# The first batch's front of the second multi-head stage, issued between the dense units of the expert stage

## The chip, the core and the metric

The kernel runs on one core of a Trainium2 chip. A core has a matrix engine (PE, with its weight loads shown apart as PEld), a vector engine (DVE), a scalar engine (ACT), a general engine (POOL) and an engine that mostly issues DMA (SP). Each engine works through its own instructions in program order and waits on semaphores that the others raise. The metric is the device time of one execution in microseconds (us), the median over the runs of one kernel.

## The reference

Four layers on x of 4 batches, 128 channels and 750 positions, each after a layer norm and added to h (4 x 750 tokens of 256 channels, held as 24 tiles of 125 tokens):

```python
h = ewma(x) @ W.T + b                                   # and rotary attention, one head
h = h + attn(layernorm(h))
u = layernorm(h)
h = h + dense(u) + experts(u)                           # see below
qkv = layernorm(h) @ Wqkv                               # 16 heads of 16 channels
h = h + window_attention(rope(q), rope(k), v) @ Wout    # the last 128 positions
h = h + quantised_mlp(layernorm(h))
# dense(u):   hd = u + rmsnorm(causal_attention(u) @ wo);  hd + rmsnorm(silu(hd@w1) * (hd@w3) @ w2)
# experts(u): softmax(u@router), best 2 of 8, topw * (silu(u@ew1) * (u@ew3) @ ew2), summed, rmsnorm
```

## The kernel before

The program is a chain of stages on one core: `stage_tok_attn` (a), `stage_heads` with `local=False` (b: causal attention of the dense layer, and the routing), `stage_ffn` with `ffn_program` (c: dense and expert feed-forward), `stage_heads` with `local=True` (d: window attention) and `stage_quantised` (e). The letter stands in the names of the tiles: c_rows, d_part. Between two stages all engines meet at a barrier, and each stage takes its memory anew; h, the identity and a few tables stay.

*The expert stage (c).* The 3000 tokens are 6 chunks of 500. A chunk's dense work is 4 units, one for each 256 columns of the hidden 1024, so there are 24 units and chunk = n // 4. On PE a unit is a head (the two up projections, L160 to L162: float32 values as a high and a low part, so three matmuls for one) and a tail (the down projection, L1732 to L1734). Between them ACT makes the silu, DVE multiplies it in (L1955, here called the gating), ACT copies the high part of the product (g_hi), and DVE subtracts it to get the low part (g_lo, L1959). PE's order is head(n), tail(n - 1), head(n + 1), and so on. The first 8 units run at the stage's begin, then 54 tiles of rows sorted by expert, then units 8 to 23 one after the other. In these last units the expert results come back as well, in 12 groups of two tiles: POOL gathers the rows by indirect DMA (L1925, four for a group, six groups in flight by `GOT = 6`, though each tile has rows of its own in memory), and in unit 10 + g DVE mixes the two experts' rows of group g (the mix, L1983 and L1986), ACT sums their squares (L1844), POOL raises the variance to the power -1/2 (the root, L1913), and DVE scales (L2002, moe_finish) and adds the rows to h (L1942). At units with n % 4 == 2 the chunk before is finished in the same way: its variance, root (L1909), scaling (L1973) and four additions to h. DVE's order in such a unit:

```python
            for n in range(PRE_UNITS, UNITS):
                unit(n)
                if n % SL == 2 and n > PRE_UNITS + SL:
                    variance(n // SL - 1)
                    finish(n // SL - 1)
                if n in MOE_AT:
                    mix(MOE_AT[n])
                    moe_variance(MOE_AT[n])
                    moe_finish(MOE_AT[n])
```

*The window stage (d).* First a block prepares it: SP loads weights, masks and tables, DVE scales the weights of q, k and v (L851), ACT copies their high parts, DVE subtracts for the low ones, and POOL fills constants (three rows of ones of k_st at L863, v_ext after it) and clears the semaphores of stages past. Then the main block. Each engine has a function `step(t, kind, ...)`, and a class `Trips` gives all of them the same list of steps: each step has a time on a scale of groups of four heads, and what falls below zero for batch 0 (`trips.before`) runs first. The first 14 of these are the front of a batch: norm (statistics L1261, root L1192 on POOL, scaling L1272), three uT (transposes on PE, L939, with copies on ACT and subtractions on DVE for the two parts), four qk for q (a unit of 12 matmuls, L160 to L162, then two products with cos and sin on DVE, L1291), cut of q (POOL adds the products at L1201 and L1203; ACT and DVE cut the sum into three bfloat16 parts, L1109, L1311, L1313, the last by a subtraction on POOL, L1205), four qk for k, and cut of k. SP stores the parts to DRAM as stacks and loads them again in the layout of the scores, q_st and k_st (L886). The first scores are matmuls of L984. Batch t + 1's front runs inside batch t's loop; only batch 0's stands alone.

## Time and profile before

| | us |
|---|---|
| median of 3 runs (least to most) | 1911.55 (1911.25 to 1912.59) |
| the profiled execution in all | 1908.81 |
| its span | 1907.0 |

The mean granted clock of PE over the span is 0.868 of full speed. PE is busy for 1471.0 us of the span, DVE for 1140.2, ACT for 692.1, POOL for 309.2. The stages lie one behind the other in it; c ends and d begins near 1326 us.

### The profile page before, as it was taken

Reading aid. Unit: us, or ns where it says so; the run is one execution under the profiler, and the core shown is the slowest. Engines: PE = TensorE matmul, PEld = TensorE weight load, DVE = VectorE, ACT = ScalarE, POOL = GpSimd, SP = SyncE. Lnnn points to the kernel's source line nnn. Section 1 sums busy time; section 2 is a strip of 40 time slices with the busy share of each in tenths; the row PEclk is TensorE's granted clock in tenths of the full one; section 3 lists DMA queues with packets and bytes.
Section 4 is the critical chain, followed back from the end, with each engine's and each line's share of the span. In section 5 each row is a group of like instructions: output and inputs, shape, how many; then the busy total and the mean of one; then the engine's idle time right before and its main releaser. Section 6 shows DMA issues by size and latency. Waiting matters only on the chain. (4 is left out here: it accounts for less than half of the span.)

```text
span 1907.0 us, 32104 instructions
## 1 busy us (share of the span) xinstructions
PE 1471.0 (77%) x10886; PEld 1160.6 (61%) x10886; DVE 1140.2 (60%) x2529; ACT 692.1 (36%) x1404; POOL 309.2 (16%) x226
## 2 busy tenths in 40 slices
PE   1578784688978978887498998796268888889575
PEld 1467774455645646654387887685256766668435
DVE  2666643676676576673464443664566675767476
ACT  0122232254534434444354553332122423333275
POOL 1111003304004003200000004632302220200000
PEclk9688896798978978989699999898687988999878
DMA  2000003506117116110631333211256342230001
GB/s 94 1 1 1 0 1 99 156 14 192 27 36 201 28 34 194 58 33 2 212 122 64 101 102 85 80 33 41 86 121 191 84 125 74 85 99 16 3 0 65
DMA packets 102296, 141.11 MB, mean 74 GB/s; under 512 B 30285, under 2 KB 91062, under 8 KB 102134
## 3 DMA queue, kind: packets, MB, share of 16 engines
q1 hardware_dynamic: 86006, 120.79, 21.7%
q0 software_dynamic: 12672, 13.45, 2.6%
q10 hardware_dynamic: 3456, 4.77, 0.8%
q8 instruction: 94, 1.54, 0.3%
q14 instruction: 68, 0.56, 0.1%
HBM read 77.03 MB, written 61.27 MB: 73 GB/s over the span
## 5 line engine op out<-in xcount | busy, mean ns | idle before, releaser
L1162 ACT ACTIVATE b_probs<-b_ps 125x500 f32<-125x500 f32 (+1 forms) x352 | 187.2, 568 | 154.0 <-PE b_ps L1024 134.4
L1418 DVE TENSOR_REDUCE b_neg<-b_ps 125x1 f32<-125x500 f32 (+3 forms) x304 | 183.5, 644 | 74.5 <-PE b_ps L990 65.3
L984 PE MATMUL b_ps<-b_k_st,b_q_st 96*125 96x500 bf16 (+3 forms) x512 | 150.3, 338 | 46.8 <-DMA b_k_st<-scratch_stacks 20.5
L1162 ACT ACTIVATE d_probs<-d_ps 125x504 f32<-125x504 f32 (+1 forms) x176 | 100.4, 589 | 180.1 <-PE d_ps L1024 161.5
L1020 PE MATMUL b_ps<-b_q_st,b_k_st 99*125 99x500 bf16 (+3 forms) x512 | 146.7, 338 | 14.0 <-ACT b_probs L1162 11.7
L1418 DVE TENSOR_REDUCE d_neg<-d_ps 125x2 f32<-125x504 f32 (+2 forms) x176 | 115.2, 677 | 65.5 <-PE d_ps L987 59.9
L984 PE MATMUL d_ps<-d_k_st,d_q_st 96*125 96x252 bf16 (+2 forms) x384 | 100.7, 295 | 37.5 <-DMA d_k_st<-scratch_stacks 30.8
L984 PEld LDWEIGHTS b_ps<-b_k_st,b_q_st 96*125 96x125 bf16 x512 | 73.8, 149 | 88.1 <-DVE b_neg L1418 29.0
L1020 PE MATMUL d_ps<-d_q_st,d_k_st 99*125 99x252 bf16 (+2 forms) x384 | 95.5, 284 | 24.6 <-DMA d_q_st<-d_negT 12.7
L160 PE MATMUL c_ps<-c_hd,c_dw_hi 128*128 128x500 f32 x192 | 78.6, 410 | 40.5 <-DVE c_dw_lo L1949 20.5
L1020 PEld LDWEIGHTS b_ps<-b_q_st,b_k_st 99*125 99x125 bf16 x512 | 68.5, 146 | 57.7 <-ACT b_probs L1162 40.7
L1043 PE MATMUL b_ps<-b_probs,b_v_ext 125*32 125x238 f32 (+6 forms) x1408 | 99.8, 399 | 0.2
L987 PE MATMUL d_ps<-d_mask_q,identb 125*125 125x252 bf16 (+2 forms) x384 | 97.3, 286 | 0.0
L1024 PE MATMUL d_ps<-d_mask_k,identb 125*125 125x252 bf16 (+2 forms) x384 | 93.3, 278 | 0.0
L984 PEld LDWEIGHTS d_ps<-d_k_st,d_q_st 96*125 96x125 bf16 x384 | 57.2, 152 | 53.5 <-DMA d_k_st<-scratch_stacks 31.1
L1925 POOL DMA_INDIRECT c_rows<-scratch_slot_out,slot x48 | 62.3, 1298 | 163.4 <-DMA scratch_slot_out<-c_obufs 149.7
L160 PE MATMUL c_ps<-c_ew_hi,c_g_hi 128*128 x216 | 78.7, 364 | 5.3 <-DVE h L1942 3.6
L1024 PE MATMUL b_ps<-b_mask_k,identb 125*125 125x125 bf16 x384 | 81.8, 230 | 0.0
L161 PE MATMUL c_ps<-c_hd,c_dw_hi 128*128 128x500 f32 x192 | 77.9, 406 | 0.0
L1020 PEld LDWEIGHTS d_ps<-d_q_st,d_k_st 99*125 99x125 bf16 x384 | 55.0, 145 | 37.2 <-ACT d_probs L1162 15.5
L162 PE MATMUL c_ps<-c_hd,c_dw_lo 128*128 128x500 f32 x192 | 77.4, 403 | 0.0
L990 PE MATMUL b_ps<-b_mask_q,identb 125*125 125x125 bf16 x384 | 77.1, 234 | 0.0
(383 smaller groups left out, 4033.4 us busy)
## 6 DMA issues: line engine op xcount, KB each, us to landing
scratch_stacks<-b_part SPq DMA_DIRECT2D x48, 375.0 KB, 4.5
scratch_stacks<-d_part SPq DMA_DIRECT2D x48, 375.0 KB, 4.6
b_q_st<-scratch_stacks SPq DMA_DIRECT2D x16, 562.5 KB, 4.8
b_k_st<-scratch_stacks SPq DMA_DIRECT2D x16, 562.5 KB, 6.7
d_q_st<-scratch_stacks SPq DMA_DIRECT2D x16, 562.5 KB, 4.9
d_k_st<-scratch_stacks SPq DMA_DIRECT2D x16, 562.5 KB, 6.4
c_xrows<-scratch_slots SPq DMA_DIRECT2D x54, 128.0 KB, 2.0
c_ew_raw<-in_L_ffn_ew_dram SPq DMA_DIRECT2D x24, 256.0 KB, 6.7
```

What stands on the lines that cost most here:

```text
L160: eng.matmul(out, lhs[0], rhs[0], start=first, stop=False)
L161: eng.matmul(out, lhs[0], rhs[1], start=False, stop=False)
L162: return eng.matmul(out, lhs[1], rhs[0], start=False, stop=last)
L984: mm = pe.matmul(out, q_st[0:STACK, hh, i * TT:(i + 1) * TT], k_st[0:STACK, hh, k0:k0 + n], start=True, stop=True)
L987: mm = pe.matmul(out, identb[:TT, :TT], mask_q[:, mc:mc + n], start=False, stop=True, skip_group_check=True)
L990: mm = pe.matmul(out[:, n - TT:n], identb[:TT, :TT], mask_q[:], start=False, stop=True, skip_group_check=True)
L1020: mm = pe.matmul(out, k_st[0:ROWS, hh, j * TT:(j + 1) * TT], q_st[0:ROWS, hh, q0:q0 + n], start=True, stop=True)
L1024: mm = pe.matmul(out[:, 0:w], identb[:TT, :TT], mask_k[:, 0:w], start=False, stop=True, skip_group_check=True)
L1043: mm = pe.matmul(ps[32 * e:32 * e + 32, 4 + bank, a0 - s0:a1 - s0], v_ext[:, j, g * HG + e, :], probs[:, (g * NT + j) % 2, e, a0 - q0:a1 - ...
L1162: act.activation(dst, second_out(x, unit), ACT.Exp).then_inc(c["exp"].sem, 1)
L1418: dve.tensor_reduce(dst, ps[:TT, bank, 0:per * n].rearrange("p (m n) -> p m n", n=n), AX_X, ALU.max, negate=True).then_inc(free_sem(t, p), 1)
L1925: pool.indirect_dma_start(rows[k][:, i], None, scratch["slot_out"], bass.IndirectOffsetOnAxis(ap=slot[:, k, i:i + 1], axis=0))\
```

## The change

Batch 0's front of stage d (its first 14 steps, `FRONT`) is issued inside stage c. A table `EARLY` says for each engine at which place of which unit (ahead of the tail "h", behind it "t", or at the end "e") it issues which steps; the numbers are places in the list: 0 the norm, 1 to 3 the uT, 4 to 7 the qk of q, 8 the cut of q, 9 to 12 the qk of k, 13 the cut of k. The weights are loaded when the last expert tile is done, and prepared in units 10 and 11. For that, memory is laid out by hand (`Zone`): what the front writes lies over expert weights that are no longer needed, and a lower part of `LIVE` bytes holds what both stages need. The gathered rows shrink to a ring of five groups (`GOT * GT` tiles), so a gather of group g waits until group g - 5 has been added to h. PSUM banks 4 to 7, which the tails' sums use in turn, carry the front's units, so PE has waits for them (`GIVEN`, `TAKEN`).

Further parts: the first multiplication of the mix moves from DVE (L1983) to ACT (`moe_weigh`); the rows of ones of k_st come by DMA from a constant, in both multi-head stages; the filling of v_ext and the clearing of semaphores move in stage d from the preparation's block into the main block, on POOL; in the main block SP waits for the parts in DRAM and issues the first group's stacks, then the masks, the ones and wo (`load_rest`), then the other three groups, and PE waits for all of these loads before its first step.

The core of the diff, without changes of indentation (`stage_heads` lost a level of it, `n_loads` counts the loads, and the functions prepare, step and wait_free are handed to stage c in an object `early`):

```diff
+class Zone(Memory):
+
+
+    def __init__(self, nc, stack, keep, start, end):
+        super().__init__(nc, stack, keep)
+        self.place, self.end = start, end
+
+    def sb(self, name, shape, dt):
+        at, size = self.place, int(np.prod(shape[1:])) * (2 if dt == BF16 else 4)
+        self.place = at + -(-size // 32) * 32
+        assert self.place <= self.end, name
+        return self.nc.alloc_sbuf_tensor_at(name, shape, dt, offset=at)
+
+
...
-    def run(self, eng, step):
+    def run(self, eng, step, skip=0):
 
-        for t, steps in ((-1, self.before), (0, self.first)):
+        for t, steps in ((-1, self.before[skip:]), (0, self.first)):
             for s in steps:
...
+    FRONT = 14 if local else 0
...
+    def in_front(t, p):
+        return isinstance(t, int) and t == -1 and p < FRONT_UNITS
+
         def bank_of(t, p):
+        if in_front(t, p):
+            return 4 + p % 2 if p < len(UT) else 6 + (p - len(UT)) % 2
             return SIDE[trips.number(t, p)[1] % NS]
...
+    def load_rest(sp):
+        src = io["L1_attn_Wout" if local else "L0_ffn_wo"]
+        sp.dma_start(mask_q[:], io["mask_window_q" if local else "mask_causal_q"]).then_inc(load, 16)
+        sp.dma_start(mask_k[:], io["mask_window_k" if local else "mask_causal_k"]).then_inc(load, 16)
+        sp.dma_start(k_st[STACK:ROWS], io["one_rows"]).then_inc(load, 16)
+        sp.dma_start(wo[:], src.rearrange("(k p) e -> p k e", p=P)).then_inc(load, 16)
+        if not local:
...
+    def prepare_dve(dve, part=None):
+        for n in range(3) if part != 1 else ():
...
+    def fill(pool):
+        pool.memset(v_ext[:, :, :, HD:2 * HD], 0.0).then_inc(set_const, 1)
+        pool.wait_ge(set_const, 1)
+        pool.memset(v_ext[:, :, :, HD:HD + 1], 1.0).then_inc(set_const, 1)
+        for sem in used:
+            pool.sem_clear(sem)
...
-                pool.memset(k_st[STACK:ROWS], 1.0).then_inc(set_const, 1)
...
+                if n == 1 and not (local and isinstance(t, int) and t == -1):
...
+            if in_front(t, p):
+                last = p - 2
+                if p >= len(UT) + 2 or p == 2:
+                    pe.wait_ge(c[f"free{last % NS}"].sem, c[f"free{last % NS}"].at(0, last // NS + 1))
+                return bank_of(t, p)
...
+    def front_step(name, eng, k):
+        if name not in begun:
+            begun[name] = factories[name](eng)
+            if name == "pe":
+                eng.wait_ge(set_lo, 3)
+        begun[name](-1, *trips.before[k])
...
+    def main():
+        with nc.Block(no_gpsimd_drain=True) as block:
+            @block.sync
+            def _(sp):
+                step = sp_steps(sp)
+                if local:
+                    sp.wait_ge(c["parts_out"].sem, at("parts_out", -1, 1))
+                    for g in range(GROUPS):
+                        step.load_group(-1, g)
+                        if g == 0:
+                            load_rest(sp)
+                trips.run(sp, step, FRONT)
+                if not local:
+                    for k in range(3):
+                        sp.wait_ge(c[f"hdT_out{k}"].sem, c[f"hdT_out{k}"].at(B - 1))
+
+            @block.tensor
+            def _(pe):
...
+            def _(pe):
+                if local:
+                    pe.wait_ge(load, n_loads)
+                trips.run(pe, pe_steps(pe), FRONT)
...
-GOT = 6
+GOT = 5
...
+EARLY = {"pe": {("t", 15): (1, 2), ("t", 16): (3,), ("t", 19): (4, 5), ("h", 20): (6, 7), ("h", 21): (9, 10, 11, 12)},
+         "act": {("t", 15): (1, 2), ("t", 16): (3,), ("t", 21): (8,), ("t", 22): (13,)},
+         "dve": {("t", 13): (0,), ("t", 15): (1, 2), ("t", 16): (3,), ("t", 19): (4, 5), ("h", 20): (6, 7),
+                 ("h", 21): (9, 10, 11, 12), ("t", 21): (8,), ("e", 22): (13,)},
+         "pool": {("h", 13): (0,), ("t", 20): (8,), ("t", 22): (13,)},
+         "sp": {("t", 22): (8, 13)}}
+PREPARE_AT = 10
+GIVEN = {("t", 15): 2, ("t", 19): 3}
+TAKEN = {16: 3, 20: 11}
+LIVE = 2 * 8000 + 3 * 4096 + 2 * 1024 + 10 * 32 + 2 * SL * WF * 4 + (1 + 2 * GOT * GT) * D * 4
...
+            for k in range(4):
+                sp.wait_ge(o_out[k], stores_of(k))
+            sp.wait_ge(s["D_mm"], SLOT_TILES)
+            early.prepare("sp", sp)
...
+            ahead("sp", sp, "t", UNITS - 2)
...
-                    pe.wait_ge(s["h_upd"], CT * (c - 1))
+                    pe.wait_ge(s["h_upd"], chunk_added[c - 2])
+                if n in TAKEN:
+                    early.wait_free(pe, TAKEN[n])
...
+                ahead("pe", pe, "h", n)
                 tail(n - 1)
+                if ("t", n) in GIVEN:
+                    pe.wait_ge(s["h_upd"], chunk_added[GIVEN["t", n]])
+                ahead("pe", pe, "t", n)
...
+            def moe_weigh(g):
+                act.wait_ge(got[g % GOT], 16 * 2 * GT * (g // GOT + 1))
+                for i in range(g * GT, (g + 1) * GT):
+                    act.activation(rows[0][:, ring(i)], rows[0][:, ring(i)], ACT.Copy, scale=chosen[:, i, 0:1])\
+                       .then_inc(s["weighted"], 1)
...
+                if n == PREPARE_AT:
+                    early.prepare("act", act)
+                ahead("act", act, "t", n)
                 if n % SL == 1 and n > PRE_UNITS + SL:
                     squares(n // SL - 1)
+                if n + 1 in MOE_AT:
+                    moe_weigh(MOE_AT[n + 1])
                 if n in MOE_AT:
...
+                    if g >= GOT:
+                        pool.wait_ge(s["h_upd"], group_added[g - GOT])
...
+                ahead("pool", pool, "h", n)
                 if n in MOE_AT:
                     moe_root(MOE_AT[n])
+                ahead("pool", pool, "t", n)
...
+                ahead("dve", dve, "h", n)
...
-                    dve.tensor_scalar(rows[0][:, i], rows[0][:, i], chosen[:, i, 0:1], None, ALU.mult)\
-                       .then_inc(s["mixed"], 1)
-                    dve.wait_ge(s["mixed"], 2 * i + 1)
-                    dve.scalar_tensor_tensor(rows[1][:, i], rows[1][:, i], chosen[:, i, 1:2], rows[0][:, i],
-                                             ALU.mult, ALU.add).then_inc(s["mixed"], 1)
+                    dve.wait_ge(s["weighted"], i + 1)
+                    dve.scalar_tensor_tensor(rows[1][:, ring(i)], rows[1][:, ring(i)], chosen[:, i, 1:2],
+                                             rows[0][:, ring(i)], ALU.mult, ALU.add).then_inc(s["mixed"], 1)
...
+                if n in (PREPARE_AT, PREPARE_AT + 1):
+                    early.prepare("dve", dve, n - PREPARE_AT)
+                if n == 13:
+                    dve.wait_ge(s["h_upd"], group_added[NT // GT - 1])
+                ahead("dve", dve, "t", n)
                 if n % SL == 2 and n > PRE_UNITS + SL:
                     variance(n // SL - 1)
                     finish(n // SL - 1)
+                    assert add_to_h.done == chunk_added[n // SL - 1]
+                ahead("dve", dve, "e", n)
                 if n in MOE_AT:
                     mix(MOE_AT[n])
```

## Rows read from the trace of the kernel before

**Rows 1.** The page, its first line.
```profile
span 1907.0 us, 32104 instructions
```

**Rows 2.** Stretches around the boundary: per engine us busy (instructions); granted clock; DMA.
```profile
core 0: us, PE busy (x) PEld busy (x) DVE busy (x) ACT busy (x) POOL busy (x), PEclk, DMA share, GB/s
...
1194.00:1204.00 10.00, 4.95 (x12) 4.03 (x13) 6.09 (x13) 2.22 (x6) 8.49 (x8) 0.50 0.29 73
1204.00:1231.00 27.00, 27.00 (x154) 23.83 (x154) 15.83 (x36) 10.41 (x28) 18.16 (x16) 1.00 0.25 61
...
1326.00:1341.00 15.00, 0.00 (x0) 0.00 (x0) 5.47 (x10) 1.78 (x3) 11.80 (x3) 0.50 0.42 130
1341.00:1394.00 53.00, 14.11 (x62) 13.41 (x63) 20.34 (x44) 4.67 (x5) 13.35 (x7) 0.60 0.41 117
```

**Rows 3.** Timeline of the boundary: start us, us, engine, line [idle before <- releaser].
```profile
1325.77 0.41 DVE L1942 TENSOR_TENSOR h<-h,c_ps 125x256 f32<-125x256 f32 x1
1326.74 10.09 POOL L863 MEMSET d_k_st<- 3x12000 bf16 x1 [3.56 <-POOLq L1575]
...
1335.71 3.77 DVE L851 TENSOR_SCALAR d_o<-d_pv_sb 128x256 f32<-128x256 f32 x6 [9.53 <-DMA d_sin<-in_sin_heads_dram]
...
1342.45 2.06 DVE L1261 BATCH_NORM_STATS2 d_stats<-h 125x6 f32<-125x256 f32 x6 [1.16 <-PEq L801]
...
1346.70 2.03 DVE L1272 TENSOR_SCALAR d_u<-h,d_mv,d_rstd 125x256 f32<-125x256 f32 x6 [1.44 <-POOL d_rstd L1192]
...
1376.26 1.72 DVE L1311 TENSOR_TENSOR d_rest<-d_rot,d_part 128x1500 f32<-128x1500 f32 x1 [4.58 <-ACT d_part L1109]
...
1379.04 3.02 POOL L1205 TENSOR_TENSOR d_part<-d_rest,d_part 128x1500 bf16<-128x1500 f32 x1 [4.29 <-DVE d_part L1313]
1386.45 0.33 SPq L886 DMA_DIRECT2D d_q_st<-scratch_stacks  x1
...
1393.82 0.37 PE L984 MATMUL d_ps<-d_k_st,d_q_st 96*125 96x125 bf16 x1 [30.81 <-DMA d_k_st<-scratch_stacks]
```

**Rows 4.** Timelines of DVE and PE in units 10 to 23.
```profile
1196.77 0.88 DVE L2002 SCALAR_TENSOR_TENSOR c_rows<-c_rows,c_rms_m,c_moe_w 125x256 f32<-125x256 f32 x2 [11.45 <-POOL c_rms_m L1913]
...
1224.93 1.25 DVE L1955 TENSOR_TENSOR c_ag<-c_ag,c_ps 128x500 f32<-128x500 f32 x2
...
1230.77 1.67 DVE L1973 SCALAR_TENSOR_TENSOR c_ps<-c_ps,c_rms,c_ff_w 125x256 f32<-125x256 f32 x4 [2.25 <-POOL c_rms L1909]
...
1239.15 0.76 PE L160 MATMUL c_ps<-c_hd,c_dw_hi 128*128 128x500 f32 x1 [4.47 <-DVE c_ag L1955]
...
1278.54 0.46 PE L160 MATMUL c_ps<-c_hd,c_dw_hi 128*128 128x500 f32 x1 [3.34 <-DVE c_ag L1955]
...
1304.95 0.39 PE L160 MATMUL c_ps<-c_hd,c_dw_hi 128*128 128x500 f32 x1
...
1315.44 0.39 PE L1732 MATMUL c_ps<-c_dw_hi,c_g_hi 128*125 128x256 f32 x1 [2.07 <-DVE c_g_lo L1959]
```

**Rows 5.** Instructions by line, the whole span: ns least/median/most, first and last start.
```profile
L1983 DVE TENSOR_SCALAR c_rows<-c_rows,chosen x24: 344/346/741, 1182.2 to 1299.6; 125x256 f32<-125x256 f32 x24
...
L1986 DVE SCALAR_TENSOR_TENSOR c_rows<-c_rows,chosen x24: 483/484/489, 1182.6 to 1300.0; 125x256 f32<-125x256 f32 x24
```

**Rows 6.** Groups by line, 1204 to 1231 us: busy us, mean ns; idle before.
```profile
L1925 POOL DMA_INDIRECT c_rows<-scratch_slot_out,slot x12 | 15.3, 1272 | 3.4 <-issue 3.4
```

**Rows 7.** Instructions on d_ps, 1341 to 1394 us: ns least/median/most, first and last start.
```profile
L162 PE MATMUL d_ps<-d_uT_hi,d_w_lo x16: 327/338/517, 1352.6 to 1362.7; 128*128 128x376 f32 x8, 128*128 128x374 f32 x8
L939 PE MATMUL d_ps<-ident,d_u x12: 415/415/470, 1347.5 to 1349.8; 125*128 125x125 f32 x12
L1291 DVE TENSOR_TENSOR d_prod<-d_ps,d_sin x8: 535/543/552, 1354.6 to 1370.7; 128x376 f32<-128x376 f32 x4, 128x374 f32<-128x374 f32 x4
```

**Rows 8.** Groups by line, 1341 to 1394 us.
```profile
L1201 POOL TENSOR_TENSOR d_rot<-d_prod 128x750 f32<-128x750 f32 x2 | 3.0, 1520 | 14.8 <-DVE d_prod L1291 14.8
...
L1109 ACT ACTIVATE d_part<-d_rot 128x1500 bf16<-128x1500 f32 x2 | 2.9, 1452 | 22.5 <-POOL d_rot L1203 22.5
```

More of the change, by code:

```diff
@@ new lines, in stage_heads @@
+    rstd = m.sb(f"{L}_rstd", [TT, NT], F32)
+    u = m.sb(f"{L}_u", [TT, NT, D], F32)
+    uT_hi = m.sb(f"{L}_uT_hi", [P, KC, T], F32R)
+    uT_lo = m.sb(f"{L}_uT_lo", [P, KC, T], F32R)
+    part = [m.sb(f"{L}_part{k}", [P, 2, KC, T], BF16) for k in range(3)]
+    rest = m.sb(f"{L}_rest", [P, KC, T], F32)
+    q_st = low.sb(f"{L}_q_st", [ROWS, H, T], BF16)
+    k_st = low.sb(f"{L}_k_st", [ROWS, H, T], BF16)
+    v_ext = low.sb(f"{L}_v_ext", [TT, NT, H, 2 * HD], F32)
+    neg = low.sb(f"{L}_neg", [TT, NT, H], F32)
@@ new lines, in stage_heads @@
+        for seg, k0, n, mc in segs:
+            per = max(1, min(HG, BANK // n))
+            for h0 in range(0, HG, per):
+                firsts.append((i, seg, h0, per, k0, n, mc))
+    SEC_BANKS = 2
+    seconds = []
+    for j in range(NT):
+        whole = min(pw, T - j * TT)
+        for c0 in range(0, whole, BANK // TT * TT):
+            n = min(BANK // TT * TT, whole - c0)
+            nh = max(1, min(HG, BANK // n))
+            for h0 in range(0, HG, nh):
+                seconds.append((j, h0, nh, n, c0))
@@ new lines, in at, with unit_done, bank_of @@
+    def at(name, t, which, k=None):
+        return count_at(c, name, t, which, k)
+    def unit_done(t, p):
+        trip, units = trips.number(t, p)
+        return c["unit_mm"].at(trip, units + 1)
+    FRONT_UNITS = sum(s[0] in trips.units for s in trips.before[:FRONT])
+    def in_front(t, p):
+        return isinstance(t, int) and t == -1 and p < FRONT_UNITS
+    def bank_of(t, p):
+        if in_front(t, p):
+            return 4 + p % 2 if p < len(UT) else 6 + (p - len(UT)) % 2
+        return SIDE[trips.number(t, p)[1] % NS]
@@ L1638, in stores_of, with additions, ring, ahead @@
             return 16 * len(range(k, SLOT_TILES, 4))
+        def additions():
+            done, chunks, groups = 0, {}, {}
+            for c in range(PRE):
+                done += CT
+                chunks[c] = done
+            for n in range(PRE_UNITS, UNITS):
+                if n % SL == 2 and n > PRE_UNITS + SL:
+                    done += CT
+                    chunks[n // SL - 1] = done
+                if n in MOE_AT:
+                    done += GT
+                    groups[MOE_AT[n]] = done
+            return chunks, groups
+        chunk_added, group_added = additions()
+        def ring(i):
+            return i % (GOT * GT)
+        def ahead(name, eng, place, n):
+            for k in EARLY[name].get((place, n), ()):
+                early.step(name, eng, k)
         block = stack.enter_context(nc.Block(no_gpsimd_drain=True))
```

1831 lines of the change are left out of this document (914 added, 917 removed).

## The prediction, made before the change was run

> **What bounds the kernel now.** Three views were read, from coarse to fine: the page for the span, the table of stretches around the stage boundary, and the timeline of that boundary with PE's and DVE's idle times in the dense units ahead of it. The span is 1907.0 us [rows 1]. At the boundary the engines follow one another with little overlap: from 1326 to 1341 PE does nothing at all, and from 1341 to 1394 it is busy 14.11 of 53 us, DVE 20.34 [rows 2]. The timeline shows the chain. The expert stage's last addition to h ends at 1326.18; the barrier costs 0.56 us; weights and tables are loaded, and DVE starts on them only at 1335.71; the norm starts at 1342.45, the last part of k is under way from 1379.04 for 3.02 us, the stacks come back by DMA issued from 1386.45, and the first score matmul runs at 1393.82 [rows 3]. So 1393.82 - 1326.18 = 67.6 us lie between the two stages, and nothing else of the program runs in them.
>
> The dense units ahead of it are another world: from 1204 to 1231 PE is busy 27.00 of 27 us at full clock, while DVE has 15.83 [rows 2]. One unit of PE (a head and the tail before it) takes 1315.44 - 1304.95 - 2.07 = 8.4 us. But PE stands still before some heads: 4.47 us before head 16, 3.34 before head 20, 2.07 before tail 23, and DVE itself waits 11.45 us in unit 10 for a POOL that is issuing gathers [rows 4]. All of these are waits for DVE's in-order chain. What the change puts into the units is therefore paid where it makes that chain longer, and is free only in those idle times.
>
> **What is removed.** The whole stretch of 67.6 us becomes: barrier 0.56, then issue of the first group's stacks to first score, 1393.82 - 1386.45 = 7.4 us [rows 3], plus something for the new wait of PE on every remaining load, whose issues now stand behind the first group's. Four more issues of about 0.33 us [rows 3] come ahead of the last of them, and each load then takes about as long as the stacks' own; I take 0.8, with bounds 0 and 2.6 (the first preparation's loads needed 1335.71 - 1326.74 = 9.0 us from first issue to use, 1.6 more than 7.4, and one more us for the longer queue). Together 8.7, so 58.9 us go (57.1 to 59.7). POOL's 10.09 us memset [rows 3] goes too; in the first heads stage it stood beside loads that end later, so it gives nothing there, and one more DMA issue in front of DVE's wait costs about 0.4. POOL's fill of v_ext and its clearing of semaphores now run beside the first scores and are needed only by the second scores, so they cost nothing.
>
> **What the units pay.** I follow the shift of PE's heads against the present trace.
>
> Preparation in units 10 and 11: six scalings (3.77 us from 1335.71 [rows 3] when they stood alone) fall into the 11.45 us in which DVE waits for POOL [rows 4], and the subtraction in unit 11 is taken up by PE's spare time there. Nothing. If POOL were free earlier, they would cost these 3.8 us.
>
> Unit 13, norm: from 1342.45 to 1346.70 + 2.03 it takes 6.3 us [rows 3], including the round trip to POOL. The multiplication moved to ACT gives back two times 0.35 us per unit [rows 5] and a hand-off, 0.76. DVE's gating of unit 14, at 1224.93 now [rows 4], comes 5.5 later, and head 15 waits for it. I take 5.3 (bounds 4 and 6.5).
>
> Unit 14, gathers: with five ring slots the gathers of group 8 may be issued only after DVE has added group 3 to h, just before that gating, where they now need only POOL's own previous step. Four of them take 4 x (1.27 + 0.3) = 6.2 us [rows 6], and behind them in POOL's queue stands the root that DVE needs next. DVE waited 2.25 us for it [rows 4]; it will wait about 4.4, less the 0.76. With hand-offs head 16 loses 1.7 more (0 to 3).
>
> Units 15 to 19: the first two transposition units fall into the idle time before head 16, the first pair of projection units into that before head 20. What takes their place as the late one is DVE, whose own additions (three subtractions of 0.68, four products of 0.54 [rows 7]) are nearly the five units' savings of 0.76. The second pair, behind head 20, costs PE some 2.1 us; a head 20 that starts without an idle time in front runs at the full clock and gives most of that back. Net 0.2 (-1 to 3).
>
> Unit 21: four projection units stand between head 21 and tail 20, on two banks. DVE must form its gating (1.25 us [rows 4], after ACT), then eight products of 0.54 = 4.3 [rows 7], with two hand-offs to PE, because units three and four wait for the banks of one and two, and tail 20 waits for the last. 2.2 + 4.3 + 0.7 = 7.2 us, all on PE's path (6 to 9: the 48 projection matmuls take 11.1 us now, part of them at the low clock [rows 7]).
>
> Unit 21, cutting q into parts: after tail 20 come g_hi and g_lo 1.9, ACT's copy 1.45 [rows 8], rest and cast 2.8 (1376.26 to 1379.04), POOL's subtraction 3.02 [rows 3], and behind it in POOL's queue the root of the last expert group, then DVE's scaling and adding, 2.3 in all. That is 11.5 us to the gating that head 23 waits for, where a unit of PE takes 8.4: 3.1 us (1 to 5).
>
> Unit 22, cutting k: it stands before the gating of unit 23. From head 23 to tail 23 it is now 10.5 us [rows 4]. It becomes 1.9 for g_hi and g_lo, 1.2 for variance and root, 3.1 for POOL's two sums [rows 8], 1.45 for the copy, 2.7 for rest and cast, 2.5 for the gating and the next g_hi and g_lo: 12.9. So 2.4 more (1 to 4). The parts reach memory before the stage's last additions end, so SP's new wait for them is met.
>
> Sum of the losses: 5.3 + 1.7 + 0.2 + 7.2 + 3.1 + 2.4 = 19.9 us. Net gain 58.9 - 19.9 - 0.4 = 38.6. The profiled execution took 1908.81 us in all, its span 1907.0; 1908.81 - 38.6 = 1870.2. The median of the runs shown lies 2.7 above the profiled one, so I forecast 1873 us.
>
> **A rule that speaks against it.** POOL's sums and subtractions will run beside DVE instructions with two SBUF operands. In the present trace DVE's one-input scaling of gathered rows takes 344 ns at the least and 741 at the most, while the two-input one beside it keeps 483 to 489 [rows 5]; no large POOL subtraction runs beside a two-input DVE instruction there. The Trainium skill, SBUF — State Buffer, section "Who interferes with whom", says that VectorE with two SBUF inputs and a GpSimd operation that reads SBUF take one port pair for a whole instruction, the later one standing still. By it the sum would be the second rival's, below; by the row, the one above.
>
> **The rivals.**
> *The units hide nearly all of it.* The idle times before heads 16 and 20 and tail 23 are 9.9 us, and DVE is busy only 15.83 of 27 us [rows 2, 4]. Against it: DVE works in program order, and its new steps stand ahead of gatings. PE alone would still have 2.8 us of transposes and 11.1 of projections [rows 7], less 9.9: 4 us, a gain of 54, 1858 us.
> *POOL holds up DVE.* In unit 20 the two sums of 1.5 [rows 8] start with the scaling of expert group 10, in unit 21 the 3.02 us subtraction with the mix, in unit 22 the other one with g_lo. Two to three us each where DVE would have gone on: 6.5 in all, 1880 us.
> *The new loads are late.* The ones for k_st now come by DMA as three rows of 24,000 bytes, and PE waits for all loads. If they take as long again as the first preparation's 9.0 [rows 3], the first score is 9 later: 1882 us.
> *Slower than before: the clock.* After the long idle time before head 12 the granted clock of the stretch is 0.50 [rows 2], the lower level of 1.2 GHz, where 2.4 is full. If the new idle times kept it there, a unit would take 8.4 us more; from 4.6 units on (38.6 / 8.4) the gain is gone, and with all of units 13 to 23 low it would be 1873 + 92 = 1965 us. Against it: in the next stretch the clock is 1.00 again [rows 2].
>
> **How the numbers follow.** Chances: the forecast 0.52, POOL holding DVE 0.28, nearly all hidden 0.08, late loads 0.07, the clock 0.03, and 0.02 for something that eats just the gain. The likeliest's own bounds are a loss of 13 to 27 and a gap of 7.9 to 10.5: 1865 to 1882. The range takes in POOL's case and the late loads and leaves out the ends: 1863 to 1886. About 0.2% is what can be told from no change, 3.8 us. Faster 0.96, within 0.01, slower 0.03.
>
> **What would show it.** First score some 39 us earlier, 8 to 10 us after the last addition to h; that addition near 1346; PE idle before head 15 of about 5 us and between head 21 and tail 20 of about 3; POOL's 3.02 us subtractions in units 21 and 22 with DVE waiting behind; DVE's scaling of rows gone and 24 copies with a scale on ACT. An end of the expert stage before 1340 or after 1353, two-input DVE instructions stretched to microseconds, or a first score more than 12 us behind the stage's end would prove the steps wrong.

## The result, and the profile after

The changed kernel takes 1885.41 us (median of 4 runs, 1883.10 to 1891.45) beside 1911.40 for the kernel before (4 runs, 1906.62 to 1912.59): ratio 0.9874, 95% interval 0.9843 to 0.9904. Forecast were 1873 and a range of 1863 to 1886. The ratio on the 1911.55 of the forecast gives 1887.5, so 24.1 us were gained where 38.6 were expected (the two medians themselves differ by 26.0): the direction is right, the size is not.

Both traces hold the same program up to the dense units behind the expert tiles, but for the rows of ones, so places are counted here from the first matmul of head 12, the first one behind the long idle time for the gathers. PE's timeline of the changed kernel shows where its heads and tails stand still (start, us, engine, line, and in brackets the idle time before it and what ended it); the first row is the same place in the kernel before, from that kernel's timeline:

```profile
1199.06 0.76 PE L160 MATMUL c_ps<-c_hd,c_dw_hi 128*128 128x500 f32 x1 [10.50 <-DVE c_ag L1955]
```

```profile
1204.74 0.76 PE L180 MATMUL c_ps<-c_hd,c_dw_hi 128*128 128x500 f32 x1 [10.39 <-DVE c_ag L2117]
...
1236.78 0.59 PE L180 MATMUL c_ps<-c_hd,c_dw_hi 128*128 128x500 f32 x1 [4.73 <-DVE c_ag L2117]
...
1251.71 0.76 PE L180 MATMUL c_ps<-c_hd,c_dw_hi 128*128 128x500 f32 x1 [3.70 <-DVE c_ag L2117]
...
1312.64 0.65 PE L180 MATMUL d_ps<-d_uT_hi,d_w_hi 128*128 128x374 f32 x1 [3.73 <-DVEq L1336]
...
1317.60 0.36 PE L1874 MATMUL c_ps<-c_dw_hi,c_g_hi 128*125 128x256 f32 x1 [1.35 <-DVEq L1336]
...
1333.33 0.78 PE L180 MATMUL c_ps<-c_hd,c_dw_hi 128*128 128x500 f32 x1 [4.40 <-DVE c_ag L2117]
...
1347.87 0.38 PE L1874 MATMUL c_ps<-c_dw_hi,c_g_hi 128*125 128x256 f32 x1 [3.24 <-DVE c_g_lo L2122]
...
1371.03 0.37 PE L1033 MATMUL d_ps<-d_k_st,d_q_st 96*125 96x125 bf16 x1 [20.07 <-DMA d_wo<-in_L_attn_Wout_dram]
```

In order these are heads 12, 15 and 16, the third pair's second half (k's projection units three and four), tail 20, head 23, tail 23 and the first score. From the starts of such rows in both traces:

| us behind head 12 | before | after | lost on the way | forecast |
|---|---|---|---|---|
| head 15 (the norm) | 27.21 | 32.04 | 4.8 | 5.3 |
| head 16 (the gathers) | 40.10 | 46.97 | 2.0 | 1.7 |
| head 21 (units 15 to 19) | 89.37 | 96.52 | 0.3 | 0.2 |
| tail 20 (k's projections) | 94.80 | 112.86 | 10.9 | 7.2 |
| head 23 (cut of q) | 105.89 | 128.59 | 4.6 | 3.1 |
| end of the last addition to h (cut of k) | 127.13 | 152.57 | 2.7 | 2.4 |
| first score | 194.77 | 166.29 | | |
| from last addition to first score | 67.64 | 13.72 | | 8.7 |

So 25.4 us are lost in the units (19.9 forecast), and 53.9 are won at the boundary (58.9 forecast). That makes 28.5; the two profiled executions differ by 1908.81 - 1883.10 = 25.7, since the changed one reaches head 12 5.7 us later and is 2.9 us faster behind the first score. The third experiment takes up the 5.7 us; where the 2.9 come from was not looked into.

Two things stand out in the rows. The first are DVE instructions of unusual length, and beside each of them a POOL instruction of the front (timelines of DVE, then of POOL):

```profile
1306.30 3.38 DVE L2162 SCALAR_TENSOR_TENSOR c_rows<-c_rows,c_rms_m,c_moe_w 125x256 f32<-125x256 f32 x2 [0.81 <-POOL c_rms_m L2070]
...
1325.89 3.69 DVE L2146 SCALAR_TENSOR_TENSOR c_rows<-c_rows,chosen,c_rows 125x256 f32<-125x256 f32 x2
...
1343.48 1.25 DVE L2117 TENSOR_TENSOR c_ag<-c_ag,c_ps 128x500 f32<-128x500 f32 x2
...
1345.37 1.85 DVE L2122 TENSOR_TENSOR c_g_lo<-c_ag,c_g_hi 128x500 fp32r<-128x500 f32 x1 [0.64 <-ACT c_g_hi L1973]
```

```profile
1306.23 1.51 POOL L1246 TENSOR_TENSOR d_rot<-d_prod 128x750 f32<-128x750 f32 x1
1307.70 1.69 POOL L1248 TENSOR_TENSOR d_rot<-d_prod 128x750 f32<-128x750 f32 x1
1326.05 3.24 POOL L1250 TENSOR_TENSOR d_part<-d_rest,d_part 128x1500 bf16<-128x1500 f32 x1 [16.65 <-DVE d_part L1355]
...
1343.64 3.04 POOL L1250 TENSOR_TENSOR d_part<-d_rest,d_part 128x1500 bf16<-128x1500 f32 x1 [4.30 <-DVE d_part L1355]
```

The usual lengths of these lines are in a view by line (ns, least/median/most):

```profile
L2162 DVE SCALAR_TENSOR_TENSOR c_rows<-c_rows,c_rms_m,c_moe_w x24: 476/484/1730, 1202.5 to 1331.5; 125x256 f32<-125x256 f32 x24
...
L2146 DVE SCALAR_TENSOR_TENSOR c_rows<-c_rows,chosen,c_rows x24: 471/478/3291, 1189.9 to 1326.3; 125x256 f32<-125x256 f32 x24
...
L2122 DVE TENSOR_TENSOR c_g_lo<-c_ag,c_g_hi x48: 665/678/1852, 950.5 to 1347.1; 128x500 fp32r<-128x500 f32 x48
```

Two scalings take 1.73 in place of 0.48, one mix 3.29, one low part 1.85 in place of 0.68: 2.5 + 2.8 + 1.2 = 6.5 us more on DVE. The gating at 1343.48, whose second operand lies in PSUM, keeps its two times 0.67 beside the same subtraction.

The second is the boundary. SP's queue there:

```profile
1358.27 0.33 SPq L933 DMA_DIRECT2D d_q_st<-scratch_stacks  x1
1358.65 0.50 SPq L933 DMA_DIRECT2D d_k_st<-scratch_stacks  x1
1359.19 0.33 SPq L856 DMA_DIRECT2D d_mask_q<-in_mask_window_q_dram  x1
1359.56 0.34 SPq L857 DMA_DIRECT2D d_mask_k<-in_mask_window_k_dram  x1
1359.94 0.54 SPq L858 DMA_DIRECT2D d_k_st<-in_one_rows_dram  x1
1360.53 0.39 SPq L859 DMA_DIRECT2D d_wo<-in_L_attn_Wout_dram  x1
```

From the first issue to the first score pass 12.76 us, where they were 7.4 [rows 3], and PE's wait ends with wo, not with the stacks.

### The profile page after: what moved, and what is told of

The parts are those of the page before. It is cut to its first block and busy times, and to the rows that moved or that the text cites. A ratio compares the mean times of both kernels' runs of the same rounds, so it can differ in the third digit from the quotient of the medians.

```text
span 1881.3 us, 32093 instructions
## 1 busy us (share of the span) xinstructions
PE 1468.7 (78%) x10886; PEld 1156.3 (61%) x10886; DVE 1132.2 (60%) x2505; ACT 700.0 (37%) x1428; POOL 287.8 (15%) x224
## 3 DMA queue, kind: packets, MB, share of 16 engines
q8 instruction: 94, 1.54, 0.4%
## 5 line engine op out<-in xcount | busy, mean ns | idle before, releaser
L180 PE MATMUL c_ps<-c_hd,c_dw_hi 128*128 128x500 f32 x192 | 80.6, 420 | 46.2 <-DVE c_ag L2117 25.4
L1069 PE MATMUL d_ps<-d_q_st,d_k_st 99*125 99x252 bf16 (+2 forms) x384 | 93.5, 280 | 27.4 <-ACT d_probs L1210 14.5
L181 PE MATMUL c_ps<-c_hd,c_dw_hi 128*128 128x500 f32 x192 | 79.7, 415 | 0.0
```

The lines of the kernel that those rows point to most:

```text
L180: eng.matmul(out, lhs[0], rhs[0], start=first, stop=False)
L181: eng.matmul(out, lhs[0], rhs[1], start=False, stop=False)
L1069: mm = pe.matmul(out, k_st[0:ROWS, hh, j * TT:(j + 1) * TT], q_st[0:ROWS, hh, q0:q0 + n], start=True, stop=True)
```

## The experiments

Experiments 1 to 4, 5 to 8 and 9 to 11 each shared a chip and its runs of the kernel before. Places are again us behind head 12 in the profile of each kernel.

| run | median | ratio to before (95%) | head 15 | head 16 | tail 20 | last addition | first score |
|---|---|---|---|---|---|---|---|
| the change | 1885.41 | 0.9874 (0.9843 to 0.9904) | 32.04 | 46.97 | 112.86 | 152.57 | 166.29 |
| 1 narrow wait | 1871.87 | 0.9837 (0.9796 to 0.9877) | 32.07 | 47.00 | 112.95 | 152.66 | 163.32 |
| 2 POOL memset | 1870.35 | 0.9826 (0.9795 to 0.9857) | 32.28 | 47.23 | 109.83 | 145.38 | 160.42 |
| 3 memset in first stage | 1879.78 | 0.9888 (0.9864 to 0.9912) | 32.19 | 47.13 | 113.09 | 152.79 | 166.87 |
| 4 sums later | 1878.77 | 0.9883 (0.9858 to 0.9908) | 32.06 | 47.01 | 112.68 | 154.77 | 169.01 |
| 5 masks first | 1870.93 | 0.9847 (0.9831 to 0.9864) | 32.29 | 47.23 | 113.28 | 152.96 | 162.80 |
| 6 sums on DVE | 1879.31 | 0.9897 (0.9880 to 0.9913) | 32.27 | 47.20 | 112.52 | 154.58 | 168.91 |
| 7 norm in pieces | 1874.63 | 0.9860 (0.9841 to 0.9879) | 27.43 | 42.29 | 107.86 | 151.45 | 165.84 |
| 8 gathers behind | 1879.66 | 0.9896 (0.9879 to 0.9912) | 32.21 | 45.64 | 112.63 | 154.71 | 168.82 |
| 9 projections spread | 1875.28 | 0.9856 (0.9817 to 0.9895) | 32.18 | 47.13 | 108.38 | 149.48 | 163.29 |
| 10 all of it | 1860.17 | 0.9785 (0.9753 to 0.9818) | 27.25 | 40.62 | 103.49 | 141.52 | 150.95 |
| 11 mix on DVE | 1881.41 | 0.9884 (0.9843 to 0.9924) | 32.88 | 47.88 | 115.99 | 156.32 | 169.99 |

Four of them, 3, 4, 6 and 8, move nothing that can be measured and show where the change itself stands in such a comparison: 0.988 to 0.990. Where nothing was touched, a place repeats within 0.5 us from kernel to kernel up to head 23. What follows does not: head 23 and tail 23 take 14.8 us together with the idle time ahead of tail 23 in the change's profile and 17.2 in experiment 4's, with the tail at 3.1 or 5.5 us. Differences of the last addition under 2.5 us are therefore not read here. The way from the last addition to the first score, where it was not touched, is 13.7 to 14.4 us, and 15.0 in experiment 2. Of the intervals of the time only experiment 10's lies clear of the change's own, so the other experiments are read by their places and not by their medians.

### The boundary: experiments 1 and 5

```diff
+    late = set_lo if local else load
...
-    n_loads = n_front + 16 * (4 if local else 10)
+    n_loads = n_front + 16 * (2 if local else 10)
...
-        sp.dma_start(k_st[STACK:ROWS], io["one_rows"]).then_inc(load, 16)
-        sp.dma_start(wo[:], src.rearrange("(k p) e -> p k e", p=P)).then_inc(load, 16)
+        sp.dma_start(k_st[STACK:ROWS], io["one_rows"]).then_inc(late, 16)
+        sp.dma_start(wo[:], src.rearrange("(k p) e -> p k e", p=P)).then_inc(late, 16)
...
                     pe.wait_ge(set_const, 2)
+                    if local:
+                        pe.wait_ge(late, 3 + 32)
```

> The changed kernel, but PE's wait ahead of its first score takes in only the preparation's loads and the two masks; the rows of ones and wo count on another semaphore, which PE waits for ahead of the first second scores. The order of the issues is as in the changed kernel. Theory A (the boundary is long because PE waits for wo and the rows of ones): the first group's stacks land 7.0 us after their first issue, so the first score starts 7 to 8 us after that issue instead of 12.8, and the kernel is 4.5 to 5 us faster than the changed one. Theory B (the stacks of the first group and the masks are themselves slow behind one another): the first score stays 12 us or more behind the issue and the time is unchanged.

Experiment 5 has the same, and this in SP's main block (`load_rest` keeps the rows of ones and wo):

```diff
+                    load_masks(sp)
                     for g in range(GROUPS):
                         step.load_group(-1, g)
-                        if g == 0:
-                            load_rest(sp)
+                    load_rest(sp)
```

> PE's wait as narrow as in the first experiment, and the two masks are issued ahead of the first group's stacks, the rows of ones and wo behind the last group's. In the first experiment the stacks landed 7.1 us after their first issue and the last mask 9.7 us after it. Theory A (what PE still waited for was the masks behind the stacks): the first score starts 7.2 to 8.2 us after the first issue of the block (12.8 in the changed kernel, 9.7 in the first experiment), 4.5 to 5.5 us gained on the changed kernel at that place. Theory B (the stacks alone need longer when masks go ahead of them): 9 us or more.

Experiment 1: the first issue and the first score stand at

```profile
1353.44 0.33 SPq L934 DMA_DIRECT2D d_q_st<-scratch_stacks  x1
...
1363.14 0.37 PE L1034 MATMUL d_ps<-d_k_st,d_q_st 96*125 96x125 bf16 x1 [17.01 <-DMA d_mask_k<-in_mask_window_k_dram]
```

and experiment 5:

```profile
1356.44 0.30 SPq L856 DMA_DIRECT2D d_mask_q<-in_mask_window_q_dram  x1
...
1357.29 0.32 SPq L938 DMA_DIRECT2D d_q_st<-scratch_stacks  x1
...
1365.32 0.34 PE L1038 MATMUL d_ps<-d_k_st,d_q_st 96*125 96x125 bf16 x1 [16.18 <-DMA d_k_st<-scratch_stacks]
```

The wait falls from 12.8 to 9.7 us when wo and the rows of ones are left out of it (3.1 of the expected 4.5 to 5; neither theory had it), and then ends with a mask; with the masks in front it is 8.9 from the first issue, 8.0 from the first stacks' own issue, and now ends with the stacks. So theory A of the fifth experiment holds but for 0.7 us: small loads that are issued behind the stacks on the same queue come in behind them. Counted from the first issue of the block, the better order is worth 0.8 us (9.7 to 8.9), since the two masks now stand 0.85 us in front of the stacks. The boundary is 13.7 us in the change, 10.7 in experiment 1, 9.8 in experiment 5. The Trainium skill, DMA: Bandwidth & Descriptors, section "Queues, rings and completion order", says that a DMA engine consumes the descriptors of one ring in order; the order in which the waits end agrees (from the first issue 9.7 us with a mask, 12.8 with wo, which was issued behind it).

### POOL and DVE: experiments 2, 4 and 6

```diff
+                if local and isinstance(t, int) and t == -1:
+                    pool.memset(rot[:], 0.5).then_inc(c["rope_sum"].sem, 1)
+                    pool.wait_ge(c["rope_sum"].sem, at("rope_sum", t, which, 2 * n + 1))
+                    pool.memset(rot[:], 0.5).then_inc(c["rope_sum"].sem, 1)
+                    pool.wait_ge(c["part1"].sem, at("part1", t, which, n + 1))
+                    pool.memset(o_full[:, 3 * n:3 * n + 3], 0.0)
+                    pool.memset(part[2][:, n, 0], 0.0)
+                    pool.memset(part[2][:, n, 1], 0.0).then_inc(c["part2"].sem, 1)
+                    return
```

> The changed kernel, but POOL's two sums and its subtraction in the front of batch 0 are replaced by memsets that keep POOL busy for about as long (two of 1500 elements for the sums, one of 768 and two of 750 for the subtraction); the rotated q and k and the third part of batch 0 are so left out. Theory A (POOL's two-input instructions hold DVE's two-input ones): in unit 20 the two scalings of rows at 1.73 us, in unit 21 the mix at 3.29 and in unit 23 the low part at 1.85 return to 0.48, 0.48 and 0.68, and the expert stage ends 5 to 7 us earlier, counted from head 12. Theory B (DVE is late for its place in the queues and for POOL's duration alone): DVE's instructions keep their lengths and the stage's end moves by under 1 us.

DVE and POOL at the first two of the places (timelines):

```profile
1300.60 0.88 DVE L2172 SCALAR_TENSOR_TENSOR c_rows<-c_rows,c_rms_m,c_moe_w 125x256 f32<-125x256 f32 x2 [0.81 <-POOL c_rms_m L2080]
...
1316.82 0.87 DVE L2156 SCALAR_TENSOR_TENSOR c_rows<-c_rows,chosen,c_rows 125x256 f32<-125x256 f32 x2
```

```profile
1300.51 1.36 POOL L1247 MEMSET d_rot<- 128x1500 f32 x1
1301.93 1.35 POOL L1249 MEMSET d_rot<- 128x1500 f32 x1
1316.96 0.74 POOL L1251 MEMSET d_o<- 128x768 f32 x1 [13.68 <-DVE d_part L1365]
```

Under POOL instructions that run at the same time but read nothing, both DVE pairs have their usual length. Tail 20 comes 3.0 us earlier and the last addition 7.2 us earlier: theory A. (Two memsets are together 0.5 us shorter than the two sums, and three are 1.0 to 1.2 shorter than a subtraction, which is a part of the 7.2.)

```diff
+                if n == 20:
+                    pool.wait_ge(s["h_upd"], group_added[10])
                 ahead("pool", pool, "t", n)
```

> The changed kernel with one wait more: POOL starts the two sums of q only when DVE has added expert group 10 to h. Theory A (POOL's sums hold DVE's two-input scaling of rows in unit 20): the two scalings fall from 1.73 to 0.48 us, the gating of unit 21 and with it tail 20 come 2.5 us earlier though POOL starts later; 1 to 3 us in the end. Theory B (no holding): POOL's later sums change nothing, or make the cut of q and the time up to 3 us later.

```profile
1297.27 0.88 DVE L2164 SCALAR_TENSOR_TENSOR c_rows<-c_rows,c_rms_m,c_moe_w 125x256 f32<-125x256 f32 x2 [0.81 <-POOL c_rms_m L2070]
...
1301.99 0.55 DVE L1333 TENSOR_TENSOR d_prod<-d_ps,d_cos 128x376 f32<-128x376 f32 x1 [2.00 <-POOL d_rot L1248]
```

The two scalings take 0.88 us again, as theory A has it, but tail 20 comes only 0.2 us earlier: k's first product overwrites the products that POOL is still adding, so DVE now stands 2.00 us for POOL. The sums cost 2 to 2.5 us either way, by holding DVE or by the wait.

```diff
+                if in_front(t, p) and (n, ec, s) == (0, 1, 1):
+                    dve.tensor_tensor(rot[:, 0], prod[:, 0], prod[:, 1], ALU.subtract).then_inc(c["rope_sum"].sem, 1)
+                    dve.tensor_tensor(rot[:, 1], prod[:, 2], prod[:, 3], ALU.add).then_inc(c["rope_sum"].sem, 1)
```

> The changed kernel, but the two sums of q in the front are made by DVE itself, right behind q's last product, and not by POOL. Theory A (the sums cost by holding DVE for 2.5 us, and when they are put off, by keeping k's products waiting for 2.0): DVE pays about 1.7 us for them and nothing else; tail 20 comes 0.5 to 1.5 us earlier than in the changed kernel, counted from head 12. Theory B (only POOL's time matters and DVE has none to spare): tail 20 comes 1.7 us later.

POOL skips these two sums. Tail 20 comes 0.3 us earlier: less than the 0.5 to 1.5 of theory A, and not the 1.7 later of theory B, so neither held as it was written. DVE's own work costs nearly what the stall did.

### What was suspected ahead of head 12: experiment 3

```diff
+        if not local:
+            pool.memset(k_st[STACK:ROWS], 1.0).then_inc(set_const, 1)
...
+        if local:
             sp.dma_start(k_st[STACK:ROWS], io["one_rows"]).then_inc(load, 16)
```

> The changed kernel, but in the first multi-head stage the rows of ones are made by POOL's memset again, and its load by DMA is left out there. Between the start and head 12 the changed kernel's profile is 5.7 us longer than that of before, though nothing else was changed there. Theory A (that comes from the load of the rows of ones): head 12 starts 4 to 6 us earlier than in the other kernels of this call. Theory B (it is a difference between executions): head 12 stands within the spread of the other kernels, and the time is the changed kernel's within 2 us.

The first multi-head stage, from its first matmul to the next stage's, in the view by stretches of the kernel before, the changed one, this one and experiment 10's:

```profile
310.30:934.80 624.50, 495.60 (x4120) 338.21 (x4120) 392.16 (x948) 257.21 (x530) 100.12 (x75) 0.85 0.30 86
```

```profile
308.90:940.80 631.90, 499.01 (x4121) 340.77 (x4121) 392.43 (x948) 257.22 (x530) 100.00 (x75) 0.84 0.30 85
```

```profile
312.20:934.80 622.60, 496.01 (x4120) 338.75 (x4120) 392.59 (x948) 257.32 (x530) 100.02 (x75) 0.85 0.29 86
```

```profile
306.50:925.10 618.60, 495.69 (x4121) 339.52 (x4121) 392.42 (x948) 257.35 (x530) 100.22 (x75) 0.85 0.30 87
```

The instructions are the same but for that one, PE's busy time differs by at most 3.4 us and the other engines' by less, the stage takes 618.6 to 631.9 us, and the kernel with the memset lies inside what those with the load show. Theory B: the 5.7 us ahead of head 12 belong to one execution and not to the change, since experiment 10's kernel, with the load and all the rest, takes less than the kernel before. The granted clock is lower in the longest (0.84 against 0.85), but that this alone makes the difference was not tested.

### Places in the units: experiments 7, 8, 9 and 11

```diff
+                    if n in (13, 14):
+                        early.norm(dve, 3 * (n - 13))        # three tiles' statistics (13) or scaling (14)
                     moe_variance(MOE_AT[n])
+                    if n in (13, 14):
+                        early.norm(dve, 3 * (n - 13) + 1)    # the other three
                     moe_finish(MOE_AT[n])
```

> The changed kernel, but the norm is cut into pieces that stand where DVE waits for ACT's squares and for POOL's root: three tiles' statistics at each such place of unit 13, the aggregation ahead of the chunk's scaling in unit 14, three tiles' scaling at each place of unit 14. No instruction is left out. Theory A (the norm costs 4.8 us at head 15 because it stands in front of a gating, while the waits of the expert groups beside it hold 1.6 to 1.9 us of idle time in each unit): head 15 stands 0.5 us or less later than in the kernel before, counted from head 12, and 2 to 4 us are left of it at head 17, since unit 14 pays for the aggregation. Theory B (DVE has no time to spare there): the 4.8 us come back at head 16.

```profile
1224.14 1.06 DVE L1606 BATCH_NORM_STATS2 d_stats<-h 125x6 f32<-125x256 f32 x3
1226.31 0.17 DVE L2170 TENSOR_SCALAR c_rms_m<-c_ss_m 125x2 f32<-125x2 f32 x1 [1.10 <-ACT c_rows L2015]
1226.38 1.07 DVE L1606 BATCH_NORM_STATS2 d_stats<-h 125x6 f32<-125x256 f32 x3
1227.38 0.86 DVE L2181 SCALAR_TENSOR_TENSOR c_rows<-c_rows,c_rms_m,c_moe_w 125x256 f32<-125x256 f32 x2
```

DVE still waits 1.10 us for ACT behind the first three statistics, and the second three fill the wait for POOL's root, so the scaling follows at once. Head 15 stands where it stood before (27.43, 27.21), and 2.2 us are left at head 16, 1.7 at head 17: theory A, which had 2 to 4 there. Tail 20 keeps the 5.0 us; the last addition shows only 1.1 of them, in the part that does not repeat.

```diff
             for n in range(PRE_UNITS, UNITS):
+                if n < 12:
+                    gather(n)
...
                 ahead("pool", pool, "t", n)
+                if n >= 12:
+                    gather(n)
```

> The changed kernel, but from unit 12 on POOL issues a unit's gathers behind its roots and not ahead of them. Theory A (with five slots the gathers wait for DVE's additions and then stand in front of the root that DVE waits for, 2.0 us at head 16): head 16 comes 2 us earlier, counted from head 12. Theory B (the 2.0 us come from elsewhere, such as the norm's late gating): head 16 moves by under 0.5 us.

Head 16 comes 1.3 us earlier, so the gathers are most of the 2.0 us; but by tail 20 only 0.2 are left of it. On its own it is worth nothing that can be measured.

```diff
-EARLY = {"pe": {("t", 15): (1, 2), ("t", 16): (3,), ("t", 19): (4, 5), ("h", 20): (6, 7), ("h", 21): (9, 10, 11, 12)},
+EARLY = {"pe": {("t", 15): (1, 2), ("t", 16): (3,), ("h", 19): (4, 5), ("t", 19): (6, 7), ("h", 20): (9, 10), ("t", 20): (11, 12)},
...
-GIVEN = {("t", 15): 2, ("t", 19): 3}
+GIVEN = {("t", 15): 2, ("h", 19): 3}
```

> The changed kernel, but the eight projection units stand in four pairs, one behind each head and each tail of units 19 and 20, in place of one pair behind tail 18, one behind head 20 and four units between head 21 and tail 20; DVE makes the sums of q itself, as in the sixth experiment. Theory A (unit 21 loses 10.9 us because two banks carry four units in a row and PE waits for DVE's products with the tail behind it): PE stands still for under 1 us between head 21 and tail 20, and tail 20 comes 4 to 7 us earlier than in the changed kernel, counted from head 12; a pair then costs PE its own 2.2 us. Theory B (DVE has too much to do in units 19 to 21 whatever the order): tail 20 moves by under 2 us.

The same places stand for DVE, which also makes the sums of q, worth 0.3 us in experiment 6. Tail 20 comes 4.5 us earlier and no idle time is left ahead of it: theory A.

```diff
+                    dve.tensor_scalar(rows[0][:, ring(i)], rows[0][:, ring(i)], chosen[:, i, 0:1], None, ALU.mult)
...
-                    moe_weigh(MOE_AT[n + 1])                 # on ACT
```

> The changed kernel with the mix's first multiplication on DVE again. Theory A (the multiplications on ACT give DVE back about 0.76 us in each unit): units in which PE waits for DVE lose 0.5 to 1 us each, so head 16 comes 1 to 2 us later, tail 20 1.5 to 3, and the stage's end 2 to 4, counted from head 12. Theory B (DVE waited in the same place for something else): under 0.5 us in all.

Head 16 is 0.9 us later, tail 20 3.1, the last addition 3.75: theory A, but for 0.1 us at the first two. By the places the multiplication on ACT pays a part of the front; the median cannot tell it.

### All of it: experiment 10

Its edits are those of experiments 5, 7, 8 and 9 with these:

```diff
+                if n == 19:
+                    early.cut(dve, 0, 0)                     # DVE: sums of q, behind its last product
+                if n == 21:
+                    early.cut(dve, 1, 0)                     # sums of k, while ACT makes g_hi
+                    if n in (20, 21):
+                        early.cut(dve, n - 20, 1)            # rest, ahead of the expert group's variance
+                    if n in (20, 21):
+                        early.cut(dve, n - 20, 2)            # cast, ahead of its scaling
+                if n in (20, 21):                            # POOL: third part
+                    pool.wait_ge(s["h_upd"], group_added[n - 10])
```

> What the experiments so far point to, together: masks ahead of the stacks and the narrow wait, the norm in pieces, the gathers behind the roots, the projection pairs spread over units 19 and 20, both pairs of sums on DVE, the two cuts one unit earlier with DVE's parts of them in its waits for ACT and POOL, and POOL's two subtractions only when DVE has added the unit's expert group. Theory A (the loss in the units is made of places, not of work): the expert stage's last addition comes 139 to 145 us behind head 12 (152.6 in the changed kernel, 127.1 before), the first score 9.8 us later, and the kernel is 10 to 16 us faster than the changed one, 31 to 40 us faster than before. Theory B (DVE's and PE's added work fills these units in any order): the last addition stays beyond 149 us, and only the 4 us of the boundary are gained.

```profile
1296.19 1.25 DVE L2166 TENSOR_TENSOR c_ag<-c_ag,c_ps 128x500 f32<-128x500 f32 x2
1297.36 2.85 DVE L1631 TENSOR_TENSOR d_rot<-d_prod 128x750 f32<-128x750 f32 x1
1300.13 0.93 DVE L1632 TENSOR_TENSOR d_rot<-d_prod 128x750 f32<-128x750 f32 x1
...
1309.89 2.39 DVE L2173 TENSOR_TENSOR c_g_lo<-c_ag,c_g_hi 128x500 fp32r<-128x500 f32 x1
```

```profile
1296.35 3.07 POOL L1257 TENSOR_TENSOR d_part<-d_rest,d_part 128x1500 bf16<-128x1500 f32 x1 [1.67 <-DVE h L2153]
...
1308.69 3.05 POOL L1257 TENSOR_TENSOR d_part<-d_rest,d_part 128x1500 bf16<-128x1500 f32 x1 [1.66 <-DVE h L2153]
```

The last addition stands at 141.5 and the first score 9.4 us behind it; the time is 0.9785 of before, 39 us less in the medians, and its interval lies below the changed kernel's. Theory A. Two collisions are left in it: a sum beside POOL's subtraction takes 2.85 us, the one behind it 0.93, while the gating ahead of it, with an operand in PSUM, is not touched; and in unit 22 a low part beside the other subtraction takes 2.39 in place of 0.68.

## Why the prediction was wrong

**The bound, the boundary and the units.** The reading was right: 67.6 us between the stages, of which the barrier and the stacks' way are left, and units in which each DVE step in front of a gating is paid in full. Four terms held: the norm (4.8 for 5.3), the gathers (2.0 for 1.7), units 15 to 19 (0.3 for 0.2), and no loss from the preparation in units 10 and 11 (heads 13 and 14 follow head 12 at the old distances). The six scalings of that term had not stood alone in the old trace, though: two of them took 1.27 and 1.54 us beside POOL's memsets, where the median of the six is 0.39. The memset in the first heads stage gave nothing, as foreseen.

**The first step that failed** is the choice under "A rule that speaks against it": the sum went by the row in which a one-input instruction varies beside POOL, and left the two-input case at nothing. The second rival priced that at 6.5 us, in three places of two to three us. The trace shows 2.5, 2.8 and 1.2 us, 6.5 in all, at those places; experiment 2 takes away 7.2. That the sum agrees to a tenth is partly luck: the third place costs 1.7 in experiments 4, 6, 7 and 9. And the trace of before could have settled the choice. The prediction says that no large POOL subtraction runs beside a two-input DVE instruction there, but one does, and a sum as well:

```profile
70.34 2.24 DVE L519 TENSOR_TENSOR a_qk_lo<-a_rot,a_qk_hi 128x752 fp32r<-128x752 f32 x1
...
1455.21 0.60 DVE L1431 TENSOR_TENSOR d_neg<-d_neg 125x4 f32<-125x4 f32 x1
```

```profile
70.27 1.51 POOL L441 TENSOR_TENSOR a_rot<-a_prod 128x750 f32<-128x750 f32 x1 [6.52 <-DVE a_prod L511]
...
1452.77 3.03 POOL L1205 TENSOR_TENSOR d_part<-d_rest,d_part 128x1500 bf16<-128x1500 f32 x1 [4.30 <-DVE d_part L1313]
```

Both DVE instructions read two operands in SBUF; the medians of their lines are 0.94 and 0.16 us, and the second ends within 0.02 us of the subtraction. The rule of the Trainium skill, SBUF — State Buffer, section "Who interferes with whom", which makes a two-input DVE instruction and a POOL instruction that reads SBUF exclude one another, agrees with 1.73, 3.29 and 1.85 us, and its exception for instructions that only write agrees with experiment 2. Without that share the projections of k are at 7.9 us (10.9 - 3.0; 7.2 forecast, bounds 6 to 9), and the cut of q at about 2.4 (13.53 us from tail 20 to head 23 in experiment 2, where POOL's part is some 1 us shorter, 11.10 before; 3.1 forecast).

**The second** is "Four more issues of about 0.33 us come ahead of the last of them ... I take 0.8, with bounds 0 and 2.6". From the first issue to the first score it is 12.76 us, not 7.4 + 0.8 = 8.2, and from the last addition to that issue 0.97 and not 0.56 (0.56 again in experiments 6, 9 and 11). The term took each load to need as long from its issue as the stacks, and so counted the issues and not the transfers, which follow the stacks on one queue: of the 5.4 us beyond 7.4, 3.1 go with wo and the rows of ones (experiment 1), and the other 2.3 end with a mask (9.7 against 7.4); with the masks ahead 0.8 of these come back. The third rival had late loads, with 9 us and the rows of ones; here it is 5 us, and wo comes last.

**The third** is that the rivals were treated as exclusive. The forecast less the second rival's 6.5 and the 5.0 that the boundary came out longer (13.7 for 8.7) is 38.6 - 6.5 - 5.0 = 27.1 us, and 28.5 is what the profile shows at the first score. Each had a chance, but no case had both, so the range ended at 1886. Two of the signs that it named itself came true: two-input DVE instructions of microseconds, and a first score more than 12 us behind the stage's end (13.7).

**The clock.** The rival with a slower kernel did not come about, but a piece of it is in the last row of the table. From head 23 to tail 23 it takes 14.5 us, not the 12.9 of the sum (10.5 before): the idle time ahead of tail 23 grew by 1.2 us, and head 23, behind 4.40 us of idle time, runs at a mean granted clock of 0.63 and takes 8.5 us where it took 5.6 before at 1.00:

```profile
1304.90:1310.40 5.50, 5.50 (x27) 4.59 (x27) 3.41 (x9) 1.72 (x3) 1.01 (x1) 1.00 0.00 0
```

```profile
1333.30:1341.60 8.30, 8.27 (x24) 6.74 (x25) 5.62 (x13) 3.14 (x4) 3.96 (x3) 0.63 0.00 0
```

(the first is the kernel before, the second the changed one; the clock is the third figure from the end). Tail 23 in return was faster here (3.1 us, 4.4 before), so that the row's 2.7 for 2.4 is partly luck. From execution to execution this pair moves by 2.4 us; what decides it was not settled.

## What to carry to other kernels

Work that fills the gaps of a busy stretch is priced on the engine whose in-order chain paces that stretch: in which place of its program it stands decides more than how long it is (the same norm costs 4.8 us at head 15 in one place and 0.2 in another, and in experiment 10, with the gathers moved as well, 0.5 are left at head 16). Before POOL is given such work, look at what DVE runs beside it: two SBUF operands there cost up to the rest of POOL's instruction, where that reads SBUF too. A wait should take in only what the next instruction reads, and the small loads that it needs go ahead of the large ones; and where two rivals can happen together, the range needs a case for both.

## What the hardware showed that was not expected

A DVE instruction with two SBUF operands does not share time with POOL's subtraction, it stands until that ends: the mix that started at 1326.29, 0.24 us behind POOL's 3.24 us subtraction, ended 0.29 us behind it. Two small loads behind two large ones on a queue made PE wait 0.8 us longer from the first issue than the same loads ahead of them (9.7 against 8.9), and two more that the first scores did not need 3.1 us more. And one stage with nearly the same instructions and busy times took between 618.6 and 631.9 us from one execution to the next.
